# Mamba-2 block with gated FFN, fp32 on one core: a unit's projections dealt out anew, squares in PSUM, input and norm steps moved

## The chip, the cores and the metric

One core of one Trainium2 chip runs the whole program. The metric is the time of one execution in device microseconds (us). All arithmetic is fp32; matrix products of the projections are made from a high and a low part of each operand (three passes: high·high, low·high, high·low), so each weight tile and each activation is first split in two.

## The reference

```python
x = hidden                                            # 2 rows (batch) x 512 tokens x 512
proj = x @ in_proj_w.T                                # gate 8192, xBC 8192+2*8*128, dt 128
xBC = silu(conv1d(xBC, 4 taps, causal) + conv_b)      # per channel
xs, B, C = split(xBC)                                 # 128 heads x 64; 8 groups x 128 states
dt = clip(softplus(dt + dt_bias)); dA = dt * -(1..128); cs = cumsum(dA) in chunks of 128 tokens
Ydiag = ((C B^T) * tril(exp(cs_l - cs_s))) @ (xs * dt)
Yoff  = (C @ state before the chunk) * exp(cs)
y  = Ydiag + Yoff + xs * D
yg = y * silu(gate)
yg = yg * rsqrt(mean(yg^2 over the group's 1024 channels) + 1e-5) * norm_w
x  = layernorm(x + yg @ out_proj_w.T)
x  = layernorm(x + (silu(x @ Wg.T) * (x @ Wu.T)) @ Wd.T)   # FFN of 1376
```

## The kernel before

**Units and steps.** Work is cut into 16 units (row b, group g; `u`), rows outermost, and each unit into 4 steps of 128 tokens (`n`, 64 in all; `q = n % 4`). A step runs the scan for its chunk. While the steps of unit u run, the projections of unit u+1 are made in between: ten conv tiles c0 to c9 (eight of x, then B and C) and eight gate tiles g0 to g7. Each is one job of twelve matmuls of 128x512 into one of three PSUM banks (`ring`). `jobs_of(n)` deals them over five places, j[0] to j[4], of a step; `late(n)` says whether j[3] runs ahead of the output projection of step n-1 or after it. In the last unit there is no next unit: there the jobs are those of the FFN of the first row (x0 to x3 transpose its four chunks, f0 to f10 are pairs of gate and up tiles), and `tail` holds the pairs that are left after the last step.

**A step on TensorE:** j[0]; the product of C and B and a transpose of B; (not for q=0) Yoff into pA; j[1]; j[2]; (not for q=3) the chunk's state into pA; then the sum of squares and the output projection of step n-1 (24 matmuls: L1124, L1127, L1130); j[3], j[4]; eight transposes of x; the 16 head products of Ydiag into pB (L1232).

**Each job's helpers.** A conv tile: ScalarE's first tap (L619), three taps on VectorE (L777), ScalarE's silu (L627). A gate tile: ScalarE's silu (L632). Each weight tile is loaded by SyncE's queue five jobs ahead, rounded by ScalarE (L609) and its low part made by GpSimd (L504) three jobs ahead. In the second step of each unit (q=1) ScalarE and VectorE also scale and split the eight tiles of the output weight (L700, L911), which the third part of the output projection (L1130) reads one by one.

**y of a step.** VectorE adds (L828) and multiplies with the gate (L835); ScalarE rounds y (L679) and squares it (L684); VectorE adds the squares of a token's eight tiles (L870); TensorE sums over partitions into pB (L1136). The squares go to `ysq` in SBUF, written with the eight tiles innermost, so that the reduce reads in a row.

**Between the rows.** At the start of step 28 the second row's input is loaded (behind the last gate tile of the first row), rounded by ScalarE (L735) and split by VectorE (L982); the projections of unit 8 wait for that. The sums of the first row's output projections (`acc`) are stored to DRAM in steps 29 to 32, loaded back at step 60 and there normed, four chunks at once (`layernorms(0)`), before TensorE transposes them (L1093).

Every engine's order is written out by hand in program order; engines wait for each other by semaphores.

Of the kernel before, what the change touches and what calls it, by code (L numbers as in the profile page):

```python
# [13 lines left out]
P = 128  # L14
# [31 lines left out]
def build(nc, hid_t, hid_rows, w_pieces, w_dt, conv_wb, chan, dt_bias, w_out, ffn_gate, ffn_up, ffn_down,  # L46
          neg_heads, identity, tri, last_row, out, cs_rows, ecs_rows, stat_rows, sums):
    with ExitStack() as ctx:
# [30 lines left out]
        ysq = sb("ysq", [P, P * XT])  # L79
# [9 lines left out]
        bT = sb("bT", [P, P])  # L89
        small = sb("small", [P, 8])  # L90
        ssq, rstd = small[:, 0:2], small[:, 2:4]
# [18 lines left out]
        absz = ysq[:, :]  # L110
        ysq_lt = ysq[:, :].rearrange("p (l t) -> p l t", t=XT)
# [7 lines left out]
        bst = cacc[:, 0, 0:6 * CPB].rearrange("p (c s) -> p c s", c=CPB)  # L119
        bag = cacc[:, 0, 6 * CPB:8 * CPB].rearrange("p (c s) -> p c s", c=CPB)  # L120
        ln_rstd = cacc[:, 0, 8 * CPB:9 * CPB]
# [130 lines left out]

        def late(n):

            return n % CPB == 1 and n // CPB + 1 < U

        IN_STEPS = 10
# [33 lines left out]
        LN_SETS = [tuple(range(CPB))] + [(c,) for c in range(CPB, NCH)] + [(c,) for c in range(NCH)]  # L291
        LN2 = 1 + NCH - CPB
# [5 lines left out]
        def _(sp):  # L298
# [133 lines left out]
            for n in range(NS):  # L432
# [4 lines left out]
                if n == CPB * (G - 1):  # L437

                    sp.wait_ge(gate_mm, gno(G - 1, XT - 1))
                    for h in range(2):  # L440
                        sp.dma_start(hid_room[:, 1, 2 * h:2 * h + 2, :], hid_t[:, 2 * h:2 * h + 2, S:2 * S]
                                     ).then_inc(hid_in[h], 16)
# [24 lines left out]
                for job in j[3]:  # L467
                    load_after(job)
                if CPB * (G - 1) + 1 < n <= CPB * G + 1:
# [22 lines left out]
        def _(pool):  # L492
# [71 lines left out]
            for n in range(NS):  # L564
# [15 lines left out]
                if n == CPB * (U - 1):  # L580
                    ln_rs(0)
                for job in j[3] + j[4]:
                    split_after(job)
                if n > CPB * (U - 1) + 1:
                    ln_rs(n - CPB * (U - 1) - 1)

            for job in tail:
                split_after(job)
            y_rest(NS - 1)
            ln_rs(3)  # L590
            rs(NS - 1)
            ln_rs(4)
# [9 lines left out]
        def _(act):  # L602
# [126 lines left out]
            for n in range(NS):  # L729
                u, q = divmod(n, CPB)  # L730
                j = jobs_of(n)
                if n == CPB * (G - 1):
                    for h in range(2):
                        act.wait_ge(hid_in[h], 32)
                        act.activation(hid[:, 0, 2 * h:2 * h + 2, :], hid_room[:, 1, 2 * h:2 * h + 2, :], ACT.Copy  # L735
                                       ).then_inc(hid_hi, 1)
# [19 lines left out]
                evacuate(j[4])  # L756

            evacuate(tail)
            y_rounded(NS - 1)
            y_square(NS - 1)  # L760
            evacuate([("x", c) for c in range(CPB, NCH)])
# [538 lines left out]
```

## Time and profile before

| | |
|---|---|
| median of 3 runs | 1874.85 us (1873.73 to 1877.54) |
| profiled execution | 1875.61 us, of which span 1873.8 us |
| busy share of the span | TensorE 96%, VectorE 72%, ScalarE 63%, GpSimd 47% |
| mean granted TensorE clock | 0.984 |
| DMA | 232.93 MB, mean 124 GB/s |

How to read it: TensorE is the engine that is busy nearly throughout, so the time moves when its waits or its clock move. Where in a unit it waits, and for whom, is seen in its timeline and in the list of who waited for whom; the other engines matter where they end last before a TensorE instruction.

### The profile page before, as it was taken

Reading aid. Unit: us, or ns where it says so; the run is one execution under the profiler, and the core shown is the slowest. Engines: PE = TensorE matmul, PEld = TensorE weight load, DVE = VectorE, ACT = ScalarE, POOL = GpSimd, SP = SyncE. Lnnn points to the kernel's source line nnn. Section 1 sums busy time; section 2 is a strip of 40 time slices with the busy share of each in tenths; the row PEclk is TensorE's granted clock in tenths of the full one; section 3 lists DMA queues with packets and bytes.
Section 4 is the critical chain, followed back from the end, with each engine's and each line's share of the span. In section 5 each row is a group of like instructions: output and inputs, shape, how many; then the busy total and the mean of one; then the engine's idle time right before and its main releaser. Section 6 shows DMA issues by size and latency. Waiting matters only on the chain. (4 is left out here: it accounts for less than half of the span.)

```text
span 1873.8 us, 25738 instructions
## 1 busy us (share of the span) xinstructions
PE 1792.4 (96%) x9648; PEld 1420.1 (76%) x9648; DVE 1345.6 (72%) x1624; ACT 1185.9 (63%) x1466; POOL 890.0 (47%) x637
## 2 busy tenths in 40 slices
PE   7889999999999999799999999999999999898998
PEld 6678787887878787678788787878787877686583
DVE  4787878878787878687887878787879787653121
ACT  4776767676767677576767676767777776541120
POOL 3345555555545545445555554545555454353040
PEclk9999999999999999899999999999999998898999
DMA  4833435353534343343535353535343453333030
GB/s 150 244 104 98 149 107 167 102 170 99 163 105 156 91 156 107 113 153 122 176 102 172 102 167 96 158 107 158 92 152 115 116 158 113 96 96 103 18 98 23
DMA packets 166524, 232.93 MB, mean 124 GB/s; under 512 B 26272, under 2 KB 98592, under 8 KB 166144
## 3 DMA queue, kind: packets, MB, share of 16 engines
q1 hardware_dynamic: 166400, 231.28, 40.4%
q8 instruction: 78, 1.28, 0.3%
q14 instruction: 46, 0.38, 0.1%
HBM read 224.94 MB, written 6.29 MB: 123 GB/s over the span
## 5 line engine op out<-in xcount | busy, mean ns | idle before, releaser
L1084 PE MATMUL ring<-hid,w 128*128 128x512 f32 (+1 forms) x3984 | 970.2, 398 | 19.2 <-DVE hid L982 10.7
L1084 PEld LDWEIGHTS ring<-hid,w 128*128 128x128 f32 (+1 forms) x3984 | 743.9, 189 | 192.9 <-issue 24.6
L504 POOL TENSOR_TENSOR w<-w_room,w 128x512 fp32r<-128x512 f32 (+1 forms) x332 | 426.0, 1288 | 523.9 <-ACT w L609 522.4
L777 DVE SCALAR_TENSOR_TENSOR cacc<-ring,cpar,cacc 128x511 f32<-128x511 f32 (+2 forms) x480 | 359.1, 748 | 209.2 <-ACT cacc L619 194.2
L619 ACT ACTIVATE cacc<-ring,cpar 128x512 f32<-128x512 f32 x160 | 123.9, 774 | 235.9 <-PE ring L1084 195.7
L609 ACT ACTIVATE w<-w_room 128x512 fp32r<-128x512 f32 (+1 forms) x332 | 203.7, 620 | 3.9 <-DMA w_room<-w_pieces 3.9
L689 ACT ACTIVATE E<-E 128x1024 f32<-128x1024 f32 x128 | 135.2, 1056 | 94.0 <-DVE E L857 93.9
L627 ACT ACTIVATE xc<-cacc 128x512 f32<-128x512 f32 x160 | 102.5, 641 | 115.0 <-DVE cacc L777 115.0
L1130 PE MATMUL ring<-wo,yhl 128*128 128x512 f32 x512 | 148.0, 406 | 10.3 <-DVE wo L911 10.2
L857 DVE TENSOR_TENSOR E<-E,pM 128x1024 f32<-128x1024 f32 x128 | 155.2, 1213 | 1.7
L540 POOL TENSOR_TENSOR yhl<-y,yhl 128x1024 fp32r<-128x1024 f32 x64 | 154.2, 2409 | 3.3 <-ACT yhl L679 3.3
L548 POOL TENSOR_TENSOR small<-small 128x1 f32<-128x1 f32 x64 | 35.1, 549 | 248.8 <-DVE small L895 248.7
L865 DVE TENSOR_TENSOR E<-E,pM 128x1024 f32<-128x1024 f32 x128 | 150.0, 1214 | 0.0
L684 ACT ACTIVATE ysq<-y 128x1024 f32<-128x1024 f32 x64 | 143.1, 2235 | 0.0
L518 POOL TENSOR_TENSOR xD<-xc,chp 128x1024 f32<-128x1024 f32 x64 | 121.5, 1898 | 45.4 <-DVE pB L828 45.4
L1232 PE MATMUL pB<-E,xdt 128*64 128x128 f32 x2048 | 125.9, 276 | 14.8 <-DVE E L865 14.8
L818 DVE TENSOR_TENSOR xdt<-pA,gst 128x1024 f32<-128x1024 f32 x64 | 78.1, 1220 | 81.8 <-PE pB L1232 59.8
L1130 PEld LDWEIGHTS ring<-wo,yhl 128*128 128x128 f32 x512 | 96.0, 188 | 53.6 <-DVE wo L911 36.7
L1124 PE MATMUL ring<-wo,yhl 128*128 128x512 f32 x512 | 136.5, 410 | 0.0
L526 POOL TENSOR_TENSOR xds<-xdt,gst 128x1024 f32<-128x1024 f32 x48 | 91.4, 1905 | 91.6 <-DVE xdt L818 91.6
L1232 PEld LDWEIGHTS pB<-E,xdt 128*64 128x64 f32 x2048 | 110.5, 137 | 26.9 <-DVE E L865 18.6
L695 ACT ACTIVATE E<-E 128x1024 f32<-128x1024 f32 x128 | 128.5, 1051 | 0.7
(103 smaller groups left out, 2191.2 us busy)
## 6 DMA issues: line engine op xcount, KB each, us to landing
w_room<-w_pieces SPq DMA_DIRECT2D x288, 256.0 KB, 2.9
E<-cs_rows SPq DMA_DIRECT2D x128, 512.0 KB, 4.7
wo_room<-w_out SPq DMA_DIRECT2D x64, 512.0 KB, 5.3
ecsb<-ecs_rows SPq DMA_DIRECT2D x96, 256.0 KB, 4.4
w_room<-ffn_gate SPq DMA_DIRECT2D x20, 256.0 KB, 3.1
w_room<-ffn_up SPq DMA_DIRECT2D x20, 256.0 KB, 3.2
wo_room<-hid_t SPq DMA_DIRECT2D x2, 1024.0 KB, 6.1
acc<-hid_rows SPq DMA_DIRECT2D x8, 256.0 KB, 3.6
```

The lines of the kernel that those rows point to most:

```text
L504: pool.tensor_tensor(w[:, k, 1, :, 0:r], w_room[:, k, 1, :, 0:r], w[:, k, 0, :, 0:r].bitcast(F32), ALU.subtract).then_inc(w_lo, 1)
L540: pool.tensor_tensor(yhl[:, 1, :, :], y[:, :, :], yhl[:, 0, :, :].bitcast(F32), ALU.subtract).then_inc(y_lo, 1)
L609: act.activation(w[:, k, 0, :, 0:r], w_room[:, k, 1, :, 0:r], ACT.Copy).then_inc(w_hi, 1)
L684: act.activation(ysq_lt.rearrange("p l t -> p t l"), y[:, :, :], ACT.Square, scale=GC ** -0.5).then_inc(sq_done, 1)
L689: act.activation(ev, ev, ACT.Relu, scale=-1.0).then_inc(relu_done, 1)
L777: dve.scalar_tensor_tensor(out=o, in0=bank(job)[:, 0:S - d], scalar=cpar[:, u % 2, t, TAPS - 1 - d:TAPS - d], in1=o, op0=ALU.mult, op1=ALU ...
L857: dve.tensor_tensor(ev, ev, col.unsqueeze(2).broadcast_to((P, HALF, P)), ALU.subtract).then_inc(seg_done, 1)
L865: dve.tensor_tensor(ev, ev, cbm.unsqueeze(1).broadcast_to((P, HALF, P)), ALU.mult).then_inc(score_done, 1)
L1084: mm = pe.matmul(bank(job)[0:r, :], w[:, wslot(job), x, k, 0:r], hid[:, v, k, :], start=(i == 0), stop=(i == len(passes) - 1))
L1124: pe.matmul(bank(job)[:, :], yhl[:, 0, t, :], wo[:, 0, t, :], start=(t == 0), stop=False)
L1130: mm = pe.matmul(bank(job)[:, :], yhl[:, 0, t, :], wo[:, 1, t, :], start=False, stop=(t == XT - 1))
L1232: mm = pe.matmul(pB[k % 2 * HD:(k % 2 + 1) * HD, k // 2 * P:(k // 2 + 1) * P], xdt[:, k, :], E[:, n % 2, k, :], start=True, stop=True)
```

## The change

- `jobs_of`: conv tiles per step go from 3, 2, 3, 2 to 3, 1, 3, 3, gate tiles from 2, 2, 2, 2 to 2, 3, 2, 1. The second step now holds c3, g2, g3, g4 and the fourth c7, g7, c8, c9. `late` is true for q=1 also in the last unit, and for step 27.
- The squares go to pB in PSUM, tile by tile in a row; the reduce reads them across the tiles (512 bytes apart) and writes to a small `red`. VectorE, not ScalarE, waits for the matmul that last read `red`.
- The second row's input is loaded, rounded and split at the end of step 27, behind c9 of unit 7, which now stands ahead of the output projection of step 26.
- The first row's four chunks are normed one by one in `acc` in steps 29 to 32, right after `add_out`, and stored normed; the four-chunk norm of step 60 is gone, and the transposes x0 to x3 wait for the reload alone.
- The FFN's jobs are dealt anew: x0 to x3 and f0 in step 60, f1 to f3 in step 61, f4 to f6 in 62, f7 and f8 in 63, f9 and f10 in the tail, between whose pairs the y of the last step is made.
- Scratch tensors move (`bst`, `bag`, `ln_rstd` get their own, `absz` lies in `ecsb`).

```diff
-                c = [[0, 1, 2], [3, 4], [5, 6, 7], [8, 9]][q]
-                g = [[0, 1], [2, 3], [4, 5], [6, 7]][q]
-                return [[("c", u + 1, c[0])], [("g", u + 1, g[0])], [("c", u + 1, c[1])], [("g", u + 1, g[1])],
-                        [("c", u + 1, t) for t in c[2:]]]
+                c = [[0, 1, 2], [3], [4, 5, 6], [7, 8, 9]][q]
+                g = [[0, 1], [2, 3, 4], [5, 6], [7]][q]
+                if q == 1:
+                    kinds = [("c", c[0]), ("g", g[0]), ("g", g[1]), ("g", g[2])]
+                elif q == CPB - 1:
+                    kinds = [("c", c[0]), ("g", g[0]), ("c", c[1]), ("c", c[2])]
+                else:
+                    kinds = [("c", c[0]), ("g", g[0]), ("c", c[1]), ("g", g[1]), ("c", c[2])]
...
-            return {0: [[], [], [], [], []],
-                    1: [[("x", 0), ("x", 1)], [("x", 2), ("x", 3)], f[0], f[1], []],
-                    2: f[2:6] + [[]],
-                    3: f[6:10] + [[]]}[q]
+            return {0: [[], [], [], [("x", c) for c in range(CPB)], f[0]],
+                    1: [f[1], f[2], [], f[3], []],
+                    2: [f[4], f[5], [], f[6], []],
+                    3: [f[7], [], [], f[8], []]}[q]
...
-            return n % CPB == 1 and n // CPB + 1 < U
+            return n % CPB == 1 or n == CPB * (G - 1) - 1
...
-                n = CPB * (G - 1) + q
-                sp.wait_ge(acc_done, n + 1)
+                sp.wait_ge(f_ln, q + 1)
                 sp.dma_start(sums[:, q, :], acc[:, q, :]).then_inc(acc_stored, 16)
...
-                if n == CPB * (G - 1):
-                    sp.wait_ge(gate_mm, gno(G - 1, XT - 1))
+                if n == CPB * (G - 1) - 1:
+                    sp.wait_ge(conv_mm, cno(G - 1, CT - 1))
                     for h in range(2):
                         sp.dma_start(hid_room[:, 1, 2 * h:2 * h + 2, :], hid_t[:, 2 * h:2 * h + 2, S:2 * S]
...
-                if n:
-                    act.wait_ge(ssq_mm, n)
-                act.activation(ysq_lt.rearrange("p l t -> p t l"), y[:, :, :], ACT.Square, scale=GC ** -0.5).then_inc(sq_done, 1)
+                act.activation(tview(pB), y[:, :, :], ACT.Square, scale=GC ** -0.5).then_inc(sq_done, 1)
...
-                dve.tensor_reduce(ysq[:, 0:P], ysq_lt, AXX, ALU.add
+                if n:
+                    dve.wait_ge(ssq_mm, n)
+                dve.tensor_reduce(red[:, :], tview(pB).rearrange("p t l -> p l t"), AXX, ALU.add
...
-                if n == CPB * (U - 1):
-                    dve.wait_ge(rows_in, 16 * CPB)
-                    layernorms(0)
+                if CPB * (G - 1) < n <= CPB * G:
+                    dve.wait_ge(acc_done, n)
+                    layernorms(n - 1 - CPB * (G - 1))
...
-                pe.wait_ge(f_ln, c + 1)
+                if c < CPB:
+                    pe.wait_ge(rows_in, 16 * CPB)
+                else:
+                    pe.wait_ge(f_ln, c + 1)
```

How the order moves is seen at three places. VectorE in the second step of a unit, from the reduce of the squares to the add into `acc`, before:

```order
L870 TENSOR_REDUCE ysq<-ysq 128x128
L857 TENSOR_TENSOR E<-E,pM 128x1024
L777 SCALAR_TENSOR_TENSOR cacc<-ring,cpar,cacc 128x511
L777 SCALAR_TENSOR_TENSOR cacc<-ring,cpar,cacc 128x510
L777 SCALAR_TENSOR_TENSOR cacc<-ring,cpar,cacc 128x509
L886 TENSOR_TENSOR prev<-prev,pA 128x1024
L857 TENSOR_TENSOR E<-E,pM 128x1024
L911 SCALAR_TENSOR_TENSOR wo<-wo_room,chp,wo 128x512 x8
L895 TENSOR_SCALAR small<-pB 128x1
L865 TENSOR_TENSOR E<-E,pM 128x1024 x2
```

And now:

```order
L879 TENSOR_REDUCE red<-pB 128x128
L864 TENSOR_TENSOR E<-E,pM 128x1024
L895 TENSOR_TENSOR prev<-prev,pA 128x1024
L864 TENSOR_TENSOR E<-E,pM 128x1024
L920 SCALAR_TENSOR_TENSOR wo<-wo_room,chp,wo 128x512 x8
L904 TENSOR_SCALAR small<-pB 128x1
L872 TENSOR_TENSOR E<-E,pM 128x1024 x2
```

The three taps of a conv tile are gone from between the reduce and the weight tiles.

VectorE from step 27 to step 28 (`acc` is `add_out` of step 26, `hid` the split of the second row's input, `xdt` the first instruction of step 28), before:

```order
L865 TENSOR_TENSOR E<-E,pM 128x1024 x2
L905 SCALAR_TENSOR_TENSOR acc<-ring,small,acc 128x512
L982 TENSOR_TENSOR hid<-hid_room,hid 128x1024 x2
L818 TENSOR_TENSOR xdt<-pA,gst 128x1024
L828 TENSOR_TENSOR pB<-pB,xD 128x1024
```

And now:

```order
L872 TENSOR_TENSOR E<-E,pM 128x1024 x2
L914 SCALAR_TENSOR_TENSOR acc<-ring,small,acc 128x512
L784 SCALAR_TENSOR_TENSOR cacc<-ring,cpar,cacc 128x511
L784 SCALAR_TENSOR_TENSOR cacc<-ring,cpar,cacc 128x510
L784 SCALAR_TENSOR_TENSOR cacc<-ring,cpar,cacc 128x509
L1021 TENSOR_TENSOR hid<-hid_room,hid 128x1024 x2
L825 TENSOR_TENSOR xdt<-pA,gst 128x1024
```

The taps of c9 stand after the add into `acc`, here as at the end of every unit; the split of the input stands in the same place between the steps, but what it waits for is issued earlier.

TensorE in the last step, 63, from its first FFN pair to Ydiag (L1196 is Yoff, L1136 the sum of squares of step 62), before:

```order
L1084 MATMUL ring<-hid,w 128x512 x24
L1190 MATMUL pM<-xc 128x128
L1191 MATMUL pM<-ident,xc 128x128
L1196 MATMUL pA<-xc,prev 128x128 x8
L1084 MATMUL ring<-hid,w 128x512 x48
L1136 MATMUL pB<-small,ysq 128x1
L1124 MATMUL ring<-wo,yhl 128x512 x8
L1127 MATMUL ring<-wo,yhl 128x512 x8
L1130 MATMUL ring<-wo,yhl 128x512 x8
L1084 MATMUL ring<-hid,w 128x512 x24
L1232 MATMUL pB<-E,xdt 64x128 x16
```

And now (L1208 is Yoff, L1148 the sum of squares):

```order
L1093 MATMUL ring<-hid,w 128x512 x24
L1202 MATMUL pM<-xc 128x128
L1203 MATMUL pM<-ident,xc 128x128
L1208 MATMUL pA<-xc,prev 128x128 x8
L1148 MATMUL pB<-small,red 128x1
L1136 MATMUL ring<-wo,yhl 128x512 x8
L1139 MATMUL ring<-wo,yhl 128x512 x8
L1142 MATMUL ring<-wo,yhl 128x512 x8
L1093 MATMUL ring<-hid,w 128x512 x24
L1244 MATMUL pB<-E,xdt 64x128 x16
```

The two pairs (48 matmuls) between Yoff and the sum of squares are gone from there, so that the sum of squares of step 62 follows Yoff directly; behind Ydiag the tail now holds two pairs where it held one.

## Rows read from the trace of the kernel before

**Rows 1.** The page, part 1: busy us, share, instructions of each engine
```profile
PE 1792.4 (96%) x9648; PEld 1420.1 (76%) x9648; DVE 1345.6 (72%) x1624; ACT 1185.9 (63%) x1466; POOL 890.0 (47%) x637
```

**Rows 2.** TensorE's waits, whole span: who waited for whom, total us, times, longest
```profile
PE ring L1130 <- DVE wo L911: 10.2, 63, 0.2
```

**Rows 3.** Timeline, TensorE, second step of a middle unit: start us, us, what, count
```profile
922.29 1.88 PE L1210 MATMUL pA<-xds,bT 128*128 128x512 f32 x4
...
930.64 1.33 PE L1130 MATMUL ring<-wo,yhl 128*128 128x512 f32 x4
...
936.45 1.97 PE L1232 MATMUL pB<-E,xdt 128*64 128x128 f32 x32 [0.96 <-DVE E L865]
```

**Rows 4.** Timeline, VectorE, the same step
```profile
921.13 1.21 DVE L870 TENSOR_REDUCE ysq<-ysq 128x128 f32<-128x1024 f32 x1
...
924.19 2.32 DVE L777 SCALAR_TENSOR_TENSOR cacc<-ring,cpar,cacc 128x511 f32<-128x511 f32 x3 [0.72 <-ACT cacc L619]
926.42 1.21 DVE L886 TENSOR_TENSOR prev<-prev,pA 128x1024 f32<-128x1024 f32 x1
...
928.68 5.38 DVE L911 SCALAR_TENSOR_TENSOR wo<-wo_room,chp,wo 128x512 fp32r<-128x512 f32 x8
...
934.05 2.35 DVE L865 TENSOR_TENSOR E<-E,pM 128x1024 f32<-128x1024 f32 x2
```

**Rows 5.** Groups by line, ScalarE on a step's y: busy us, mean ns
```profile
L684 ACT ACTIVATE ysq<-y 128x1024 f32<-128x1024 f32 x64 | 143.1, 2235 | 0.0
...
L679 ACT ACTIVATE yhl<-y 128x1024 fp32r<-128x1024 f32 x64 | 67.1, 1049 | 11.3 <-DVE y L835 11.3
```

**Rows 6.** Timelines of TensorE, VectorE and ScalarE, from a unit's fourth step on
```profile
876.16 0.28 PE L1136 MATMUL pB<-small,ysq 128*128 128x1 f32 x2
...
887.44 3.02 PE L1084 MATMUL ring<-hid,w 128*128 128x512 f32 x12
...
874.42 1.21 DVE L870 TENSOR_REDUCE ysq<-ysq 128x128 f32<-128x1024 f32 x1
...
887.73 1.23 DVE L818 TENSOR_TENSOR xdt<-pA,gst 128x1024 f32<-128x1024 f32 x1 [4.12 <-PE pB L1232]
...
883.02 2.01 ACT L695 ACTIVATE E<-E 128x1024 f32<-128x1024 f32 x2
```

**Rows 7.** Timelines of TensorE, VectorE and ScalarE, from step 27 to step 28
```profile
786.56 5.08 PE L1084 MATMUL ring<-hid,w 128*128 128x512 f32 x12 [10.70 <-DVE hid L982]
...
784.01 2.50 DVE L982 TENSOR_TENSOR hid<-hid_room,hid 128x1024 fp32r<-128x1024 f32 x2 [12.05 <-ACT hid L735]
...
771.38 2.01 ACT L695 ACTIVATE E<-E 128x1024 f32<-128x1024 f32 x2
```

**Rows 8.** Groups by line, ScalarE on a conv tile (first tap, silu), mean ns second
```profile
L619 ACT ACTIVATE cacc<-ring,cpar 128x512 f32<-128x512 f32 x160 | 123.9, 774 | 235.9 <-PE ring L1084 195.7 <-issue 40.2
...
L627 ACT ACTIVATE xc<-cacc 128x512 f32<-128x512 f32 x160 | 102.5, 641 | 115.0 <-DVE cacc L777 115.0
```

**Rows 9.** Stretches of low clock: length, busy (instructions) by engine, PEclk, DMA; five's sum
```profile
780.40:790.60 10.20, 4.04 (x10) 3.17 (x11) 5.95 (x5) 2.11 (x2) 2.88 (x2) 0.52 0.28 108
...
sum 44.40, PE 30.11 PEld 22.94 DVE 26.64 ACT 16.34 POOL 16.72; mean PE 6.02 PEld 4.59 DVE 5.33 ACT 3.27 POOL 3.34
```

**Rows 10.** TensorE's waits in the last unit, 1579 to 1729 us
```profile
PE pB L1136 <- DVE ysq L870: 7.5, 1, 7.5
PE ring L1084 <- DVE hid L795: 4.1, 1, 4.1
PE pA L1210 <- DVE bT L844: 3.8, 1, 3.8
PE ring L1093 <- DVE sg L928: 3.3, 1, 3.3
```

**Rows 11.** Timeline, VectorE, a chunk's norm near the end
```profile
1673.40 0.69 DVE L922 BATCH_NORM_STATS2 cacc<-acc 128x6 f32<-128x512 f32 x1
...
1675.23 0.55 DVE L928 TENSOR_SCALAR acc<-acc,cacc 128x512 f32<-128x512 f32 x1 [0.93 <-POOL cacc L556]
```

More of the change, by code:

```diff
@@ L289, in wslot @@
             return piece[job] % NW
-        LN_SETS = [tuple(range(CPB))] + [(c,) for c in range(CPB, NCH)] + [(c,) for c in range(NCH)]
-        LN2 = 1 + NCH - CPB
+        LN_SETS = [(c,) for c in range(NCH)] * 2
+        LN2 = NCH
         LN_BEFORE = [sum(len(x) for x in LN_SETS[:i]) for i in range(len(LN_SETS))]
@@ L468, in _ @@
                     load_after(job)
+                if n == CPB * (G - 1) - 1:
+                    sp.wait_ge(conv_mm, cno(G - 1, CT - 1))
+                    for h in range(2):
+                        sp.dma_start(hid_room[:, 1, 2 * h:2 * h + 2, :], hid_t[:, 2 * h:2 * h + 2, S:2 * S]
+                                     ).then_inc(hid_in[h], 16)
                 if CPB * (G - 1) + 1 < n <= CPB * G + 1:
@@ L584, in _ @@
                 if n > CPB * (U - 1) + 1:
-                    ln_rs(n - CPB * (U - 1) - 1)
-            for job in tail:
+                    ln_rs(CPB + n - CPB * (U - 1) - 2)
+            for job in tail[:2]:
                 split_after(job)
             y_rest(NS - 1)
-            ln_rs(3)
+            for job in tail[2:]:
+                split_after(job)
+            ln_rs(NCH - 2)
             rs(NS - 1)
-            ln_rs(4)
+            ln_rs(NCH - 1)
             for i in range(FT):
@@ L731, in _ @@
                 j = jobs_of(n)
[L732 to L736, printed above, removed]
                 flush()
@@ L756, in _ @@
                 evacuate(j[4])
-            evacuate(tail)
+                if n == CPB * (G - 1) - 1:
+                    flush()
+                    for h in range(2):
+                        act.wait_ge(hid_in[h], 32)
+                        act.activation(hid[:, 0, 2 * h:2 * h + 2, :], hid_room[:, 1, 2 * h:2 * h + 2, :], ACT.Copy
+                                       ).then_inc(hid_hi, 1)
+            evacuate(tail[:2])
             y_rounded(NS - 1)
             y_square(NS - 1)
+            evacuate(tail[2:])
             evacuate([("x", c) for c in range(CPB, NCH)])
@@ L918, in layernorms @@
                     dve.wait_ge(f_ln, done)
-                else:
-                    dve.wait_ge(conv_out, U * CT)
+                at_rows = {c: acc[:, c, :] if i < CPB else rows[c] for c in chunks}
                 for j, c in enumerate(chunks):
-                    dve.bn_stats(bst[:, j, :], rows[c]).then_inc(f_bn, 1)
+                    dve.bn_stats(bst[:, j, :], at_rows[c]).then_inc(f_bn, 1)
                 for j, c in enumerate(chunks):
@@ L927, in layernorms @@
                 for j, c in enumerate(chunks):
-                    dve.tensor_scalar(rows[c], rows[c], bag[:, j, 0:1], ln_rstd[:, j:j + 1],
+                    dve.tensor_scalar(at_rows[c], at_rows[c], bag[:, j, 0:1], ln_rstd[:, j:j + 1],
                                       ALU.subtract, ALU.mult).then_inc(f_ln, 1)
@@ L978, in _ @@
                 j = jobs_of(n)
-                if n == CPB * (G - 1):
-                    for h in range(2):
-                        dve.wait_ge(hid_hi, 2 + h + 1)
-                        dve.tensor_tensor(hid[:, 1, 2 * h:2 * h + 2, :], hid_room[:, 1, 2 * h:2 * h + 2, :],
-                                          hid[:, 0, 2 * h:2 * h + 2, :].bitcast(F32), ALU.subtract
-                                          ).then_inc(hid_lo, 1)
                 scaled_x(n)
@@ L1010, in _ @@
                     add_out(n - 1)
-                if n == CPB * (U - 1):
-                    dve.wait_ge(rows_in, 16 * CPB)
-                    layernorms(0)
+                if CPB * (G - 1) < n <= CPB * G:
+                    dve.wait_ge(acc_done, n)
+                    layernorms(n - 1 - CPB * (G - 1))
                 evacuate(j[3])
                 evacuate(j[4])
+                if n == CPB * (G - 1) - 1:
+                    for h in range(2):
+                        dve.wait_ge(hid_hi, 2 + h + 1)
+                        dve.tensor_tensor(hid[:, 1, 2 * h:2 * h + 2, :], hid_room[:, 1, 2 * h:2 * h + 2, :],
+                                          hid[:, 0, 2 * h:2 * h + 2, :].bitcast(F32), ALU.subtract
+                                          ).then_inc(hid_lo, 1)
                 if n > CPB * (U - 1) + 1:
                     dve.wait_ge(acc_done, n - 1)
-                    layernorms(n - CPB * (U - 1) - 1)
-            evacuate(tail)
+                    layernorms(CPB + n - CPB * (U - 1) - 2)
             finish_y(NS - 1)
+            evacuate(tail[:2])
             squares(NS - 1)
+            evacuate(tail[2:])
             dve.wait_ge(acc_done, NS - 1)
-            layernorms(3)
+            layernorms(NCH - 2)
             mean_square(NS - 1)
@@ L1135, in square_sum @@
                 pe.wait_ge(red_done, n + 1)
-                pe.matmul(pB[:, 0:1], ysq[:, 0:P], ones[:, :], start=True, stop=True).then_inc(ssq_mm, 1)
+                pe.matmul(pB[:, 0:1], red[:, :], ones[:, :], start=True, stop=True).then_inc(ssq_mm, 1)
             def x_by_token(n):
```

22 lines of the change are left out of this document (10 added, 12 removed).

## The prediction

> **What bounds the kernel now.** I read the busy shares first: TensorE is busy 96% of the span, so only its waits and its clock can move the time [rows 1]. Then its waits. One comes back in every unit: in the second step the last pass of the output projection waits for the output weight's low parts, 63 waits, about four in each of 16 units [rows 2]. They show as short idles because a matmul held by a wait is partly counted as busy; their true size is seen from the instruction behind them. Then TensorE's and VectorE's timelines of one unit. In its other three steps TensorE runs without a wait; in the second VectorE is late, and Ydiag starts only when it ends the scores [rows 3, 4]. The rest of TensorE's waits are single ones: 10.7 us between the rows [rows 7] and four in the last unit [rows 10]. After such a wait the granted clock is at its lower level, 1.2 in place of 2.4 GHz, for 7 to 10 us: five such stretches hold 30.1 us of busy TensorE at 0.52 of full clock, of which about half is lost [rows 9].
>
> **The change part by part.** *Second step of a unit.* VectorE now does, from the reduce to the weight tiles: reduce, a pass over E (both about 1.13 us from start to start), the state's add, a second pass over E. The three taps (2.24 us) between them are gone. The add cannot start before TensorE's state product ends, 922.29 + 1.9 = 924.2 [rows 3]. It started at 926.42, so everything behind it moves up by 2.2 us: weight tiles from 926.5 to 931.8, scores at 931.8, Ydiag at 934.25 in place of 936.45 [rows 3, 4]. The weight tiles no longer hold TensorE: eight matmuls from 930.64 last until 932.5, the last weight tile is there at 931.8. About 0.8 us of waiting for the scores stays. Gain 2.2 us a unit; 15 units have this deal: **33 us**. All else in the step, GpSimd's decay of the state, y's low part and ScalarE's high parts, ends earlier than these or as before.
>
> *Fourth step.* It gets the taken tile: c9 stands behind the output projection, where a gate tile stood. ScalarE is done with the step's exponentials at 885.03; then c9's first tap 0.77 to 885.8, three taps on VectorE 2.24 to 888.05, silu 0.64 to 888.7 (a table load and a weight's rounding run under the taps) [rows 4, 6, 8]. TensorE needs it for the product of C and B behind c0, at 887.44 + 2.86 = 890.3. So 1.6 us are left; beyond that each us would cost 15. VectorE had 4.1 us idle there [rows 6], so the next step's first instruction starts 0.3 us late, and the state product that it leads to stands about 8 us behind. Cost: nothing.
>
> *Squares.* ScalarE's square wrote with a 32-byte step and took 2.24 us; the same tile written in a row takes 1.05 [rows 5]. That is 1.2 us less in each of 64 steps, on an engine that is not the bound; in the units nothing of it reaches TensorE. The reduce takes 1.21 us from SBUF in a row [rows 4]; reading PSUM with a 512-byte step has no row. Its lower bound is 1.21 (no row shows a pass of this size from PSUM faster); the upper is ScalarE's factor of 2.13 for its step, which makes 2.58. The unit has room before either end hurts: in the fourth step the sum of squares follows the reduce's start by 876.16 - 874.42 = 1.74 us [rows 6], in the second the reduce may take 924.2 - 921.13 - 1.13 = 1.94 us [rows 3, 4]. I take 1.21, since the nearest row is the same instruction at the same size. Between 1.21 and 1.74 the value is worth nothing either way. VectorE's new wait for the matmul of a step earlier is over long before.
>
> The Trainium skill, "Advanced Engine Details and Errata", section Memory Cachelines, speaks against this part: consecutive accesses should share a line, of 16 bytes in SBUF and 8 in PSUM, and every access to another line is penalised. ScalarE's 2.24 against 1.05 us agrees with it on the writing side; no run here shows a read. By that rule the first rival below decides; by the row the reduce is free.
>
> *Second row's input.* Before, TensorE idled 775.9 to 786.56 and then ran 4.0 us at half clock, 2.0 lost: 12.7 us [rows 7, 9]. Now c9 ends an output projection earlier (about 767), the load is issued there and not at 776, and it has landed before ScalarE is free: the exponentials end at 773.4. But ScalarE's order still holds c9's tap and silu ahead of the rounding: 773.4 + 0.77 + 2.24 + 0.64 = 777.05, two roundings of 1.05 to 779.1, VectorE's second half 1.25 to 780.4 with its wait [rows 5, 7, 8]. TensorE's work still ends at 775.9, so 4.7 us of wait stay, and I expect the clock to fall again, as after each wait of over 3 us here; the loss lies between 0 and 5.1 us (all of the 10.2 us stretch), and I take 3.3, the mean of the other four. Gain 12.7 - 8.0 = **4.7 us**. On SyncE's queue the load stands behind a wait that the weight load ahead of it already made, so nothing behind it is held longer.
>
> *Norms one by one.* Each costs VectorE about 2.3 us and GpSimd two small instructions in steps 29 to 32 [rows 11]. VectorE idles 4 us at the end of such steps [rows 6] but for the second, where some 0.9 us reach the next step's start, whose reader is 1.2 us off; GpSimd's held weight splits are three jobs ahead, SyncE's loads behind the later store five. Cost: nothing; uncovered at most 4 x 2.3 = 9 us.
>
> *Last unit.* Removed are four waits, 7.5 + 4.1 + 3.8 + 3.3 = 18.7 us [rows 10]: the end's sum of squares now stands behind four tail jobs (over 10 us, for a chain of 7.5), the transposes need no norm, f0 no reload in the step. New or left, estimated from the rows of the same instructions: step 60 has no job ahead of its first product, which waits 1.4 us for c9's silu, and then 2.9 for the state product; x3 and f0 wait 2.0 for roundings of x0 to x3; in step 62 the reduce is 0.4 late; and in step 63 nothing stands between Yoff and the sum of squares, so TensorE waits for three VectorE passes of 1.2 (two of the off-diagonal part, the reduce) and a signal, 3.8. Together 10.5, so 8.2 less. Clock: the four stretches lost (30.1 - 4.0) / 2 = 13.0 us; I expect two (after step 60's and step 63's waits) of the mean 3.3, so 6.5 less. Gain **14.7 us**.
>
> The moves of scratch tensors cost nothing. Sum: 33.0 + 4.7 + 14.7 = 52.4 us from the profiled execution's own 1875.6 (span 1873.8 and 1.8 around it; 0.8 above the median): **1823 us**.
>
> **The rivals.** *The strided reduce takes about 2.6 us.* The unit's fourth step then waits 2.58 - 1.74 = 0.84 for the sum of squares, the second 2.58 - 1.94 = 0.64; 15 x 1.48 = 22 us, and 1.4 in each of two places of the last unit: 1823 + 25 = 1848. For it: ScalarE's factor. Against: that is another engine, memory and direction.
>
> *It takes over 3.5 us: slower than before.* Both margins are passed together, so a unit loses 2R - 3.68; 15 x that eats 52 us at R = 3.6. At four times the price, 4.85 us, the first and third steps lose too (the reduce may take about 3.6 and 3.3 there, estimated the same way): 3.1 + 2.9 + 1.3 + 1.6 = 8.9 a unit, 133 us, 1956. No row shows a factor above 2.13.
>
> *c9 comes late.* If its chain grows by more than the 1.6 us that are left, what the second step gains is paid back at the head of the next: at 2.2 us beyond, 1823 + 33 = 1856. The change then did nothing in the units; so it would if the state's add were held by something else, such as GpSimd's decay. VectorE's idle of 4.1 us speaks against.
>
> **How the numbers follow.** Forecast 0.62 (own range 1814 to 1832: clock losses after both new waits absent, 6.6 us less, or a whole stretch each and half the norms uncovered); reduce near 2.6 us 0.24, up to 1850; units unmoved 0.07; a reduce over 3.5 us 0.07, of which 0.01 falls too near its turning point to count as slower. The range 1813 to 1849 leaves out little over 0.14. A measurement of this kernel tells 0.2%, 3.7 us, from no change. Faster by more 0.92 (all but 0.01 of the first three), within 0.02, slower 0.06.
>
> **What would show it.** The reduce's mean duration near 1.21 us, and the square's near 1.05. No waits of the third pass for the weight's low part, and Ydiag of the second step waiting under 1 us. No wait of the product of C and B for c9's silu within the units, but one in step 60. One wait of 4 to 5 us before unit 8, and one near 3.8 us for the reduce in step 63, none behind the tail. Wrong would be: a reduce above 1.9 us, waits for the sum of squares in each fourth step, or a second step that still starts Ydiag late.

## The result and the profile after

The changed kernel takes 1819.4 us (median of 4 runs, 1818.1 to 1820.7), the kernel before 1874.3 beside it (1873.6 to 1877.5): a ratio of 0.9704, 95% interval 0.9687 to 0.9721, or 54.9 us less. Forecast were 1823 us and 52 less. The profiled execution took 1820.7 us, its span 1818.9, also 54.9 less than the span before.

The page after: busy time by engine, and the groups of ScalarE's square and VectorE's reduce (busy us, mean ns).

```profile
PE 1764.2 (97%) x9648; PEld 1415.5 (78%) x9648; DVE 1345.5 (74%) x1624; ACT 1120.5 (62%) x1466; POOL 888.7 (49%) x643
...
L689 ACT ACTIVATE pB<-y 128x1024 f32<-128x1024 f32 x64 | 64.9, 1014 | 0.0
...
L879 DVE TENSOR_REDUCE red<-pB 128x128 f32<-128x1024 f32 x64 | 77.6, 1213 | 1.7 <-ACT pB L689 1.6
```

TensorE has the same number of matmuls as in [rows 1] and is busy for 28 us less. That is no work saved: a matmul held by a wait, or run at the low clock, counts as busy. In the step of [rows 3] the held matmuls of the third pass start 0.66 us apart, of which 0.16 is listed as idle and 0.50 as busy; in the changed kernel the eight of that pass (below) take 1.98 us together. One of the held, before:

```profile
932.13 0.50 PE L1130 MATMUL ring<-wo,yhl 128*128 128x512 f32 x1 [0.16 <-DVE wo L911]
```

ScalarE's square fell from 2235 ns [rows 5] to 1014, and the reduce, which now reads PSUM 512 bytes apart, takes what it took.

Two of TensorE's waits after, whole span (total us, times, longest): the scores in each unit's second step, and the second row's input. The wait for the output weight [rows 2] is gone.

```profile
PE pB L1244 <- DVE E L872: 11.6, 16, 0.8
...
PE ring L1093 <- DVE hid L1021: 4.6, 1, 4.6
```

The second step of a middle unit, TensorE and then VectorE, to be read beside [rows 3, 4].

```profile
909.45 1.98 PE L1142 MATMUL ring<-wo,yhl 128*128 128x512 f32 x8
911.27 1.04 PE L1159 MATMUL pA<-ident,xc 128*128 128x128 f32 x8
913.05 1.97 PE L1244 MATMUL pB<-E,xdt 128*64 128x128 f32 x32 [0.74 <-DVE E L872]
...
899.93 1.21 DVE L879 TENSOR_REDUCE red<-pB 128x128 f32<-128x1024 f32 x1
901.06 1.21 DVE L864 TENSOR_TENSOR E<-E,pM 128x1024 f32<-128x1024 f32 x1
903.02 1.22 DVE L895 TENSOR_TENSOR prev<-prev,pA 128x1024 f32<-128x1024 f32 x1 [0.74 <-PE pA L1222]
...
905.29 5.38 DVE L920 SCALAR_TENSOR_TENSOR wo<-wo_room,chp,wo 128x512 fp32r<-128x512 f32 x8
...
910.66 2.34 DVE L872 TENSOR_TENSOR E<-E,pM 128x1024 f32<-128x1024 f32 x2
```

From the reduce to the state's add there are 3.09 us, before 5.29. The add stands at the end of TensorE's state product, with 0.74 us of idle ahead of it; the eight matmuls L1142 run in one piece.

The fourth step and the head of the next unit: TensorE, VectorE and ScalarE, beside [rows 6].

```profile
962.86 3.02 PE L1093 MATMUL ring<-hid,w 128*128 128x512 f32 x12
965.72 0.38 PE L1202 MATMUL pM<-xc 128*128 128x128 f32 x2
...
961.16 2.32 DVE L784 SCALAR_TENSOR_TENSOR cacc<-ring,cpar,cacc 128x511 f32<-128x511 f32 x3 [2.12 <-ACT cacc L626]
...
963.51 0.63 ACT L634 ACTIVATE xc<-cacc 128x512 f32<-128x512 f32 x1 [0.56 <-DVE cacc L784]
```

The product of C and B (L1202) starts at 965.72 without a wait; c9's silu is done at 964.14. The slack is 1.6 us.

From step 27 to step 28, beside [rows 7]: TensorE, ScalarE, VectorE.

```profile
766.85 1.65 PE L1093 MATMUL ring<-hid,w 128*128 128x512 f32 x3 [4.59 <-DVE hid L1021]
...
762.82 0.63 ACT L634 ACTIVATE xc<-cacc 128x512 f32<-128x512 f32 x1 [0.56 <-DVE cacc L784]
763.36 1.99 ACT L761 ACTIVATE hid<-hid_room 128x1024 fp32r<-128x1024 f32 x2
...
764.43 2.36 DVE L1021 TENSOR_TENSOR hid<-hid_room,hid 128x1024 fp32r<-128x1024 f32 x2 [1.64 <-ACT hid L761]
```

The stretches of low clock after, at the places of [rows 9] (length, busy by engine, granted clock).

```profile
764.90:771.70 6.80, 4.86 (x11) 3.79 (x12) 5.38 (x5) 0.44 (x1) 3.70 (x2) 0.52 0.26 98
1546.50:1549.90 3.40, 2.66 (x3) 1.17 (x4) 1.75 (x4) 1.97 (x2) 3.40 (x2) 0.54 0.74 232
1560.20:1567.00 6.80, 5.80 (x14) 4.53 (x15) 0.70 (x2) 1.78 (x3) 0.00 (x0) 0.52 0.47 186
1642.10:1645.50 3.40, 3.07 (x8) 2.58 (x9) 2.70 (x4) 0.00 (x0) 0.55 (x1) 0.54 0.00 0
```

And TensorE's waits in the last unit, beside [rows 10]: five in place of four, 10.6 us in place of 18.7, none in the tail.

```profile
PE pB L1148 <- DVE red L879: 4.0, 2, 3.8
PE pA L1222 <- DVE bT L851: 2.7, 1, 2.7
PE ring L1093 <- DVE hid L802: 1.4, 1, 1.4
PE pM L1202 <- ACT xc L634: 1.3, 1, 1.3
PE ring L1105 <- DVE hid L802: 1.2, 1, 1.2
```

Where the 54.9 us came from is read from the ends of Ydiag in the 64 steps of both traces. Each second step of units 1 to 14 gained 2.20 to 2.23 us, the other steps of those units nothing, but for two; unit 0 gained 1.1 behind a start that was 0.9 slower. Between steps 27 and 28 it was 5.8; step 30 lost 0.4. That is 36.9 by step 59, and the last unit and its tail gave the other 18.1.

### The profile page after: what moved, and what is told of

It is laid out like the page before. It is cut to its first block and busy times, and to the rows that moved or that the text cites. A ratio compares the mean times of both kernels' runs of the same rounds, so it can differ in the third digit from the quotient of the medians.

```text
span 1818.9 us, 25809 instructions
## 1 busy us (share of the span) xinstructions
PE 1764.2 (97%) x9648; PEld 1415.5 (78%) x9648; DVE 1345.5 (74%) x1624; ACT 1120.5 (62%) x1466; POOL 888.7 (49%) x643
## 5 line engine op out<-in xcount | busy, mean ns | idle before, releaser
L864 DVE TENSOR_TENSOR E<-E,pM 128x1024 f32<-128x1024 f32 x128 | 155.1, 1212 | 1.7
L1136 PE MATMUL ring<-wo,yhl 128*128 128x512 f32 x512 | 134.2, 404 | 0.0
L1142 PE MATMUL ring<-wo,yhl 128*128 128x512 f32 x512 | 126.6, 389 | 0.0
L1139 PE MATMUL ring<-wo,yhl 128*128 128x512 f32 x512 | 126.5, 389 | 0.0
L1139 PEld LDWEIGHTS ring<-wo,yhl 128*128 128x128 f32 x512 | 96.1, 188 | 20.0
L1142 PEld LDWEIGHTS ring<-wo,yhl 128*128 128x128 f32 x512 | 96.1, 188 | 20.0
```

What stands on the lines that cost most here:

```text
L864: dve.tensor_tensor(ev, ev, col.unsqueeze(2).broadcast_to((P, HALF, P)), ALU.subtract).then_inc(seg_done, 1)
L1136: pe.matmul(bank(job)[:, :], yhl[:, 0, t, :], wo[:, 0, t, :], start=(t == 0), stop=False)
L1139: pe.matmul(bank(job)[:, :], yhl[:, 1, t, :], wo[:, 0, t, :], start=False, stop=False)
L1142: mm = pe.matmul(bank(job)[:, :], yhl[:, 0, t, :], wo[:, 1, t, :], start=False, stop=(t == XT - 1))
```

## The experiments

All start from the changed kernel. Times are medians, to be set against 1819.4 us; the kernel before, run beside each, stayed within 1.3 us (1874.3 to 1875.6). "Cost" in one place is again the shift of Ydiag's ends against the trace of the changed kernel. At the start of the program that shift is between -2.3 and +0.3 us by step 3, nearly all of it for no reason in the edits: one to three dips of the clock in the first 120 us come or stay away. So a median is good to some 2 us, a cost inside a trace to 0.05.

**The old deal of a unit's tiles.**

```diff
-                c = [[0, 1, 2], [3], [4, 5, 6], [7, 8, 9]][q]
-                g = [[0, 1], [2, 3, 4], [5, 6], [7]][q]
+                c = [[0, 1, 2], [3, 4], [5, 6, 7], [8, 9]][q]
+                g = [[0, 1], [2, 3], [4, 5], [6, 7]][q]
...
-                    sp.wait_ge(conv_mm, cno(G - 1, CT - 1))
+                    sp.wait_ge(gate_mm, gno(G - 1, XT - 1))
```

> The changed kernel with the old deal of conv and gate tiles over a unit's steps (3, 2, 3, 2 and 2, 2, 2, 2); squares in PSUM, input load, norms and FFN as changed. Theory (the second step's 2.2 us a unit come from the deal alone): 15 x 2.2 = 33 us come back, less about 2 because no c9 stands between the last exponentials and the input's rounding and none is late for step 60: about 1850 us, and Ydiag of each second step waits again behind VectorE's taps. Rival (the units gain because ScalarE's square is 1.2 us shorter, so VectorE may start its reduce earlier): about 1820 us, no more than 2 us from the changed kernel.

Measured 1836.0 us (ratio 0.9790, 0.9777 to 0.9804): 17 us more, about half of what the theory said. Each second step lost 1.4 us, not 2.2; 1.8 and 2.9 came back between the rows and in step 60. VectorE and ScalarE in the second step of a middle unit show why:

```profile
908.18 1.21 DVE L873 TENSOR_REDUCE red<-pB 128x128 f32<-128x1024 f32 x1
909.31 1.21 DVE L858 TENSOR_TENSOR E<-E,pM 128x1024 f32<-128x1024 f32 x1
910.43 2.31 DVE L778 SCALAR_TENSOR_TENSOR cacc<-ring,cpar,cacc 128x511 f32<-128x511 f32 x3
912.66 1.21 DVE L889 TENSOR_TENSOR prev<-prev,pA 128x1024 f32<-128x1024 f32 x1
...
904.49 1.01 ACT L683 ACTIVATE pB<-y 128x1024 f32<-128x1024 f32 x1
...
909.54 0.78 ACT L620 ACTIVATE cacc<-ring,cpar 128x512 f32<-128x512 f32 x1
```

The taps follow the pass over E at once. Before, they waited 0.72 us for c4's first tap [rows 4], which stood behind the long square in ScalarE's queue, as its timeline of the same step in the kernel before shows:

```profile
917.44 2.24 ACT L684 ACTIVATE ysq<-y 128x1024 f32<-128x1024 f32 x1
...
923.39 0.77 ACT L619 ACTIVATE cacc<-ring,cpar 128x512 f32<-128x512 f32 x1
```

So with the old deal the shorter square is worth 0.82 us a unit (2.22 - 1.40). Both views hold a part: the deal gives 2.2, the square 0.8 of the same 2.2 by itself, and the two do not add up.

**The squares back in SBUF.**

```diff
...
-                act.activation(tview(pB), y[:, :, :], ACT.Square, scale=GC ** -0.5).then_inc(sq_done, 1)
+                if n:
+                    act.wait_ge(ssq_mm, n)
+                act.activation(ysq_lt.rearrange("p l t -> p t l"), y[:, :, :], ACT.Square, scale=GC ** -0.5
+                               ).then_inc(sq_done, 1)
...
-                dve.tensor_reduce(red[:, :], tview(pB).rearrange("p t l -> p l t"), AXX, ALU.add
+                dve.tensor_reduce(red[:, :], ysq_lt, AXX, ALU.add
```

> The changed kernel with the squares back in SBUF, written by ScalarE with the tiles innermost and reduced from there in a row; all else as changed. Theory (ScalarE's 1.2 us a step are off the path): square 2.24 us, reduce 1.21 us, time within 2 us of the changed kernel, 1818 to 1822 us. Rival (the short square is what lets the new deal's second step end earlier): of 1.2 us a step at least the second step's share comes back, 15 x 0.4 to 15 x 1.2, so 1825 to 1837 us.

Measured 1817.9 us (1816.7 to 1822.2): the same. The square's group is long again,

```profile
L693 ACT ACTIVATE ysq<-y 128x1024 f32<-128x1024 f32 x64 | 142.9, 2232 | 0.0
```

and no step of units 1 to 14 moved by more than 0.05 us, but step 28, by 0.2; the tap that hung on the square is no longer in the second step. Steps 60 and 63 took 1.25 and 0.9 us longer, but behind waits that are no longer than in the changed kernel: there the clock was low for more of TensorE's work (9.0 us lost in the last unit in place of 6.2). With the new deal the squares in PSUM shorten no wait, as predicted.

**The reduce done twice.**

```diff
...
+                dve.tensor_reduce(red0[:, :], tview(pB).rearrange("p t l -> p l t"), AXX, ALU.add)
                 dve.tensor_reduce(red[:, :], tview(pB).rearrange("p t l -> p l t"), AXX, ALU.add
```

> The changed kernel with the reduce of the squares done twice (the first time into a spare tensor): its price is doubled to about 2.35 us from start to start, which was the rival's case of a slow strided read. Theory (the slack behind the reduce is 0.53 us in a unit's fourth step and 0.74 in its second): 0.6 + 0.4 = 1.0 us a unit are lost, 15 x 1.0 and 1.1 in each of two places of the last unit, +17 us: about 1837 us, with waits for the sum of squares in each fourth step. Rival (VectorE is idle a quarter of the time, so it takes the 1.13 us in): within 3 us of the changed kernel, 1817 to 1823.

Measured 1840.5 us (ratio 0.9813, 0.9800 to 0.9827): 21 us more. The second reduce adds 1.13 us from start to start; each fourth step lost 0.87, each second 0.30. That is 1.17 a unit (1.0 expected); steps 28 to 31 and the last unit made up the rest. TensorE's waits:

```profile
PE pB L1150 <- DVE red L881: 15.6, 18, 4.9
PE pB L1246 <- DVE E L873: 15.0, 17, 1.0
```

So the rival of a slow strided read was rightly dear. What saved the change is that the read is not slow.

**The second row's input as late as before.** The load, rounding and split stand at the start of step 28 again, and c9 of unit 7 behind the output projection.

```diff
-            return n % CPB == 1 or n == CPB * (G - 1) - 1
+            return n % CPB == 1
...
```

> The changed kernel with the second row's input loaded, rounded and split at the start of step 28 again, behind c9, which stands behind the output projection; all else as changed. Theory (the move gains the wait's shortening from 10.7 to 4.6 us and some of the clock loss, 5.8 us between steps 27 and 28): about +5.8 us, 1825 us, a wait of about 10 us before unit 8. Rival (most of the shortening comes from the new deal, in which the last job of the unit is a conv tile and not a gate tile): within 2 us of the changed kernel.

Measured 1824.5 us, 5.1 more; inside the trace step 28 costs 6.4 us. The wait is back:

```profile
772.75 5.49 PE L1092 MATMUL ring<-hid,w 128*128 128x512 f32 x12 [10.84 <-DVE hid L989]
```

The move alone is the gain; the new deal has no part in it (with the old deal and the early input, the first experiment, the wait is 3.6 us).

**The old deal of the FFN's jobs.**

```diff
-            return {0: [[], [], [], [("x", c) for c in range(CPB)], f[0]],
-                    1: [f[1], f[2], [], f[3], []],
-                    2: [f[4], f[5], [], f[6], []],
-                    3: [f[7], [], [], f[8], []]}[q]
+            return {0: [[], [], [], [], []],
+                    1: [[("x", 0), ("x", 1)], [("x", 2), ("x", 3)], f[0], f[1], []],
+                    2: f[2:6] + [[]],
+                    3: f[6:10] + [[]]}[q]
...
-            return n % CPB == 1 or n == CPB * (G - 1) - 1
+            return n % CPB == 1 and n // CPB + 1 < U or n == CPB * (G - 1) - 1
...
-        IN_STEPS = 9
+        IN_STEPS = 10
```

> The changed kernel with the old deal of the FFN's jobs in the last unit (no jobs in step 60, x0 to x3 and f0, f1 in step 61, f2 to f9 behind, only f10 in the tail); the norms still one by one in steps 29 to 32. Theory (the last unit's gain comes from where the jobs stand, above all four tail jobs ahead of the last sum of squares): about 7 to 11 us come back, 1826 to 1831 us, with a wait of over 6 us in the tail. Rival (it comes from norming early, so that the transposes wait for a load alone): within 3 us of the changed kernel, 1817 to 1823.

Measured 1823.7 us (ratio 0.9723, 0.9710 to 0.9736): 4.4 more; in the trace the last unit and its tail cost 3.4. That is below the theory and above the rival, and the tail shows why:

```profile
1669.07 0.45 PE L1148 MATMUL pB<-small,red 128*128 128x1 f32 x2 [2.08 <-DVE red L879]
```

With the tail's one pair f10, as before, the last sum of squares waits 2.1 us and not 7.5 [rows 10]. The change also puts the last step's `finish_y` ahead of the tail's product on VectorE, so y is ready about 5 us sooner, and its square is 1.0 us shorter. I had put this gain down to the number of tail jobs; 5.4 of the 7.5 us go with the order on VectorE and the square. What does come back is, besides the 2.1 us, f0's wait for the split of the transposed chunks (5.2 us in place of 1.4) and the stretched third pass of step 61 (4.4 us from its first matmul to the next job, in the changed kernel 1.8); the wait of 3.8 us in step 63 goes.

**The norms late again.** The four chunks are normed together at step 60, and the transposes wait for that; the stores and the scratch tensors of the norm are as before with it.

```diff
...
-                if CPB * (G - 1) < n <= CPB * G:
-                    dve.wait_ge(acc_done, n)
-                    layernorms(n - 1 - CPB * (G - 1))
+                if n == CPB * (U - 1):
+                    dve.wait_ge(rows_in, 16 * CPB)
+                    layernorms(0)
...
```

> The changed kernel with the first row's four chunks normed together at step 60, ahead of the transposes, as before; the new deal of the FFN's jobs and all else as changed. Theory (the old deal of those jobs gave back only some 4 us, so the larger part of the last unit's 18 us comes from norming early): the four-chunk norm takes VectorE some 6 us behind the add into the sums, the transposes that now stand in step 60 wait for all of it, and the low clock behind adds up to 3: +6 to +10 us, 1826 to 1830 us. Rival (the transposes wait for the reload or for TensorE's own work anyway): within 3 us of the changed kernel.

Measured 1824.9 us (ratio 0.9729, 0.9716 to 0.9743): 5.5 more; in the trace 5.4 more from the end of step 59 on. The lower end of the theory is missed by half a us, and the rival is out. The transposes wait:

```profile
PE ring L1104 <- DVE sg L938: 6.0, 1, 6.0
```

Of the last unit's 18.1 us, then, some 3.4 hang on where the jobs stand and 5.4 on norming early, if the parts add up; each holds what the clock happened to lose there, which alone differs by 1 to 2 us between kernels (last section). The tail's wait fell by 5.4 in the kernel with the old deal, by the order of `finish_y` and the square; its low clock behind fell from 2.9 to 1.7. About 2.6 us of the 18.1 are not told apart.

**One weight tile ahead of the state's add.** From here on the edits try to go further; they test whether the 0.74 us in the second step are what the theory says.

```diff
+                if q == 1:
+                    scale_wo(u, 0, 1)
                 if q < CPB - 1:
                     state(n)
...
-                    scale_wo(u, 0, XT)
+                    scale_wo(u, 1, XT)
```

> The changed kernel with one of the eight output weight tiles of each second step scaled on VectorE ahead of the state's add and not behind it, where VectorE idles 0.74 us for TensorE's state product. Theory (VectorE's chain behind that product sets Ydiag's start): each unit gains one tile's 0.67 us less what of it does not fit into the idle, 15 x 0.65 = 10 us: about 1810 us, and Ydiag of the second step waits about 0.1 us in place of 0.74. Rival (something else holds Ydiag, such as the sum of squares or ScalarE's exponentials): within 2 us of the changed kernel.

Measured 1810.6 us (ratio 0.9658, 0.9645 to 0.9672). Each unit gained 0.43 us, not 0.65; another 2.6 came in step 60, where the clock fell once and not twice, and 0.9 in step 28, where it was low for 3.4 and not 6.8 us. Neither is of the edit's making: of the 8.8 us that the median fell, the units gave some 6.4. VectorE, then GpSimd:

```profile
896.50 1.14 DVE L920 SCALAR_TENSOR_TENSOR wo<-wo_room,chp,wo 128x512 fp32r<-128x512 f32 x1
897.57 1.21 DVE L895 TENSOR_TENSOR prev<-prev,pA 128x1024 f32<-128x1024 f32 x1
...
899.83 0.74 DVE L920 SCALAR_TENSOR_TENSOR wo<-wo_room,chp,wo 128x512 fp32r<-128x512 f32 x1
...
895.80 3.00 POOL L509 TENSOR_TENSOR w<-w_room,w 128x512 fp32r<-128x512 f32 x2
```

The tile took 1.14 us in place of 0.74 while GpSimd split weights, and GpSimd's two splits took 3.00 us, in the changed kernel 2.52.

**A pass over E ahead of the state's add instead.** This pass reads PSUM (`pM`).

```diff
+                if q == 1 and n + 1 < NS:
+                    exponents(n + 1, 1)
                 if q < CPB - 1:
                     state(n)
-                if n + 1 < NS:
+                if q != 1 and n + 1 < NS:
                     exponents(n + 1, 1)
```

> The changed kernel with the second of VectorE's two passes over E put ahead of the state's add in each second step, where VectorE idles 0.74 us; no weight tile is moved. A weight tile in that place took 1.15 us beside GpSimd's weight split instead of 0.74, and gave 0.43 us a unit. Theory (VectorE's instructions that read PSUM, as this pass does, keep their 1.21 us beside GpSimd): the idle goes whole, each unit gains 0.7 us, 15 x 0.7 = 10.5: about 1809 us. Rival (any instruction there is slowed as the weight tile was): 0.4 us a unit, about 1813 us.

Measured 1805.5 us (ratio 0.9626, 0.9613 to 0.9640): each unit gained 0.81 us. VectorE and GpSimd:

```profile
893.89 2.34 DVE L864 TENSOR_TENSOR E<-E,pM 128x1024 f32<-128x1024 f32 x2
896.15 1.21 DVE L895 TENSOR_TENSOR prev<-prev,pA 128x1024 f32<-128x1024 f32 x1
...
894.33 2.54 POOL L509 TENSOR_TENSOR w<-w_room,w 128x512 fp32r<-128x512 f32 x2
```

Both passes keep their time beside the same splits, and the splits theirs. Ydiag of the second step no longer waits, and stands 0.97 us behind the transposes, in the changed kernel 1.78: that is the 0.81. Beyond the units' 12 us, step 60 gave 2.4 and step 28 0.8, again the clock's.

**The two single waits filled.**

```diff
-                    3: [f[7], [], [], f[8], []]}[q]
+                    3: [f[7], [], f[8], [], []]}[q]
...
                 if n == CPB * (G - 1) - 1:
-                    flush()
                     for h in range(2):
                         act.wait_ge(hid_in[h], 32)
```

> The changed kernel with two places of its single waits changed: in step 63 the pair f8 stands ahead of the sum of squares and not behind it, and between the rows ScalarE rounds the second row's input ahead of c9's silu and not behind it. Theory: the first takes the wait of 3.8 us for the reduce and the 1.5 us that the low clock costs behind it, the second about 1.8 us of the wait between the rows: -7 us, about 1812.5 us. Rival (the waits return at the next instruction that needs VectorE, the last Ydiag or the tail's sum of squares): within 2 us of the changed kernel.

Measured 1808.8 us (ratio 0.9645, 0.9632 to 0.9658), 10.6 less where 7 were expected. The trace is 12.5 us shorter. Of these, step 63 gained 5.6 (expected were 5.3), and step 28 2.7, of which 1.7 wait (4.6 to 2.9) and 1.0 clock; nearly as much of the clock's loss (0.9 and 0.8) went in step 28 of the two kernels above, whose wait there is unchanged. Another 2.6 are the clock of step 60 again, which this edit does not touch, and 1.8 a better start.

**Weight tile and filled waits together.** The edits of both, unaltered.

> Both edits together: the weight tile ahead of the state's add, and the two single waits filled. Theory (they lie in different places and add up): -10 - 7 us, about 1802.5 us. Rival (they share their gain): 1808 to 1812 us.

Measured 1802.1 us (1801.3 to 1802.3). The time is what the theory said; that it is so close is luck, since the units gave 0.43 us each where the -10 counted 0.65, and step 60's 2.6 us of clock made up for it. Those 2.6 are in the results of both single edits and come once here, so the two gains add up to that much less.

**Pass over E and filled waits together.**

> The pass over E ahead of the state's add, together with the two filled single waits (f8 ahead of the sum of squares in step 63, the input's rounding ahead of c9's silu). Theory: 0.3 us a unit below the kernel that has the weight tile there, 1802 - 4 = about 1798 us. Rival (the pass gives what the weight tile gave): 1802 us.

Measured 1795.8 us (1795.2 to 1796.6; ratio 0.9574, 0.9560 to 0.9587), 6 below the kernel with the weight tile. It beats both kernels: 79.6 us below the kernel before, 23.5 below the changed one.

**c9 of the last unit early.**

```diff
-            return n % CPB == 1 or n == CPB * (G - 1) - 1
+            return n % CPB == 1 or n in (CPB * (G - 1) - 1, CPB * (U - 1) - 1)
```

> The kernel with the pass over E moved and both single waits filled, and c9 of the last unit made ahead of the output projection in step 59, as it is in step 27. Theory: step 60's wait of 1.3 us for c9's silu goes, while the wait of 2.7 us for the state product stays since it hangs on VectorE's order in step 60: 1.3 us less, about 1797 us. Rival (the two are one chain, so the 1.3 us come back in the second wait): no difference of over 0.5 us.

Measured 1795.8 us, no difference, but not for the rival's reason. The wait for the silu itself stayed:

```profile
1527.81 0.49 PE L1203 MATMUL pM<-xc 128*128 128x128 f32 x2 [1.25 <-ACT xc L634]
...
1522.08 2.00 ACT L700 ACTIVATE E<-E 128x1024 f32<-128x1024 f32 x2
1523.99 0.76 ACT L626 ACTIVATE cacc<-ring,cpar 128x512 f32<-128x512 f32 x1
```

TensorE makes c9 5.6 us sooner, at 1518, but ScalarE's first tap stands behind the step's exponentials in ScalarE's order, as between the rows. What would have to move is ScalarE's part; that wasn't tried.

## Why the prediction was right, step by step

- **Second step of a unit** (33.0; measured 31.0 in 14 units, and unit 0 lies in the start's noise). The gain of 2.2 a unit was exact; unit 0 shows 0.3 by its end. 0.74 us of wait for the scores stayed where 0.8 was said. The weight tiles end at 910.6, before the third pass needs the last of them, so the 63 waits of [rows 2] are gone. What I didn't see is that 0.8 of the 2.2 hung on ScalarE's square by way of c4's tap; the row said so ([rows 4], the 0.72 us behind ACT). It did not matter for the sum, since the change takes the tap out of the step as well.
- **Fourth step** (0; measured 0.0 in each unit). The slack of 1.6 us is in the trace to a tenth.
- **Squares** (0; measured 0, by the kernel with the squares in SBUF). The reduce takes 1213 ns, which settles the first two rivals. The Trainium skill, "Advanced Engine Details and Errata", section Memory Cachelines, speaks of a penalty in SBUF when each access meets another line, and for PSUM asks that every two consecutive elements be contiguous for best throughput. VectorE's fp32 read of PSUM in steps of 512 bytes took 1213 ns, the read of SBUF in a row before 1212, so there the measurement decides; ScalarE's write to SBUF in steps of 32 bytes agrees with the page (2232 ns against 1049 for a rounding of the same size written in a row). The rival's price was near: 1.17 us a unit for 1.13 us more, where its margins gave 1.0; the fourth step's was taken 0.26 too wide.
- **Second row's input** (4.7; measured 5.8). The wait is 4.59, said were 4.7. Mis-sized is the clock: the stretch is 6.8 us, its 4.86 us of busy TensorE at 0.52 cost 2.3, and taken were 3.3.
- **Norms one by one** (0; measured -0.4). One of the four lay beside a weight split of GpSimd, below.
- **Last unit** (14.7; measured 18.1). The waits add up to 10.6, said were 10.5, one by one within 0.3 us but for those at the transposes and f0 (2.6 against 2.0). The clock lost 13.5 us before and 6.2 after, both summed over the low stretches (half of TensorE's busy time in them), so 7.3 and not 6.5; two stretches were expected and three came, two of them short. Left out of the sum were two things that the profile before shows: the third pass of step 61 is stretched by weight waits as in other units (4.4 us from its first matmul to the next job, after 1.8), a sixteenth second step where the sum counted 15, and a wait of 0.9 for xdt. With them the account comes to 18.9, a little over what was measured. The reason given for the tail's share was in part the wrong one, as the kernel with the old FFN deal showed.

The units fell 1.5 us short of the sum by unit 0 and the norms took 0.4; the stretch between the rows and the last unit gave 1.1 and 3.4 more than said. The sum was 2.5 us short, and without this cancelling it would have been some 4.5: the mechanisms were right but for the tail's, the closeness is in part luck.

## What to carry to other kernels

Take the engine that is late and ask what in its queue can stand elsewhere: a tile's taps moved out of the one step in which VectorE was late gave 31 of the 55 us at no cost, because the other step had idle time ahead of a wait. After such a move, look for the idle that it leaves ahead of the next wait and put an instruction there that doesn't hang on it; that was worth another 12 us here. Moving a TensorE job gains nothing where the helper engine's own order still holds the next link.

## What the runs showed of the hardware that was not expected

Some VectorE instructions whose tensors all lie in SBUF were held up by GpSimd. Besides the weight tile above, the first of the early norms shows it, in the changed kernel (VectorE, GpSimd, and the next chunk's norm):

```profile
818.49 1.51 DVE L936 TENSOR_SCALAR acc<-acc,bag,ln_rstd 128x512 f32<-128x512 f32 x1 [0.93 <-POOL ln_rstd L561]
...
818.42 1.29 POOL L509 TENSOR_TENSOR w<-w_room,w 128x512 fp32r<-128x512 f32 x1
...
840.15 0.55 DVE L936 TENSOR_SCALAR acc<-acc,bag,ln_rstd 128x512 f32<-128x512 f32 x1 [0.93 <-POOL ln_rstd L561]
```

1.51 us in place of 0.55, and TensorE lost 0.43 in step 30; the kernel with the norms late does not lose it. The Trainium skill, "SBUF — State Buffer", section SBUF: two separate sides, says that the two engines share a pair of ports under an exclusive lock, which an instruction holds to its end, and that on VectorE's side it is for an instruction in a two-port mode, or with two inputs in SBUF beside a GpSimd instruction that reads SBUF. The rows agree: the weight tile has two inputs in SBUF, and beside it GpSimd's pair of splits took 0.5 us longer in return; the norm's scaling started 0.07 us after the split and ended only behind it. That its one SBUF input goes through two ports no run here shows.

Not every instruction within SBUF is held. The reduce of the kernel before reads one SBUF tensor and writes SBUF, and took its 1.21 us [rows 4] in the middle of GpSimd's split of y:

```profile
920.34 2.41 POOL L540 TENSOR_TENSOR yhl<-y,yhl 128x1024 fp32r<-128x1024 f32 x1
```

The passes over E and the reduce of the changed kernel, which read PSUM, kept their 1.13 us from start to start.

The clock's loss behind equal waits is not a constant. Step 60 has the same instructions in the changed kernel and in six others (the input late, the weight tile, the filled waits, both, the pass over E, and this with the filled waits), and the same waits but for one of 0.4 to 1.2 us; the low stretches there cost 4.5 us in the first and 2.6 to 3.1 in the others, and 6.4 in the kernel with the squares in SBUF, whose waits are no longer. Between the rows, behind the same wait of 4.6 us, they cost between 1.6 us (the weight tile) and 3.1 (the old deal of the FFN's jobs). What decides it no run here shows.
